# Squares for a group norm on GpSimd instead of ScalarE, and the norm's steps spread over more score steps

## The chip, the core and the metric

The kernel runs on one core of a Trainium2 chip. The core has TensorE (PE, matmuls into PSUM), VectorE (DVE), ScalarE (ACT) and GpSimd (POOL), which cannot read PSUM here, and the DMA queues of SyncE (SP). The engines run their own instruction streams and wait for each other through semaphores. The metric is the device time of one execution in microseconds, lower is better; the median of three runs before the change is 1218.32 us.

## The reference

One decoder layer on x of shape 4 x 1024 x 256: an RWKV-like attention with 16 heads of 16 channels, a cross attention over 154 context rows, and a mixture of 8 experts. The change touches only the end of the attention:

```python
y = _lion_attention(to_h(r), to_h(k), to_h(v), -jnp.exp(to_h(w)))
y = y.transpose(0, 2, 1, 3).reshape(Bn * Tn, Dn)
eps = 1e-05 * 64.0
yg = y.reshape(Bn * Tn, Hh, Kk)
mu = jnp.mean(yg, axis=-1, keepdims=True)
var = jnp.var(yg, axis=-1, keepdims=True)
yn = ((yg - mu) * jax.lax.rsqrt(var + eps)).reshape(Bn * Tn, Dn) * ln_w + ln_b
return yn.reshape(Bn, Tn, Dn) * g @ W_o.T
```

The kernel centres W_v ahead of time, so the mean of a head is zero and its variance is the mean of the squares.

## The kernel before

The four batches of the attention follow one another, then comes the expert stage, which is not touched. Within a batch the channels lie on the 128 partitions in two halves (c = 0, 1) and the 1024 tokens are in 8 tiles of 128 (t). A **score step** n = 8c + t computes all scores of one tile (`scores`, two PSUM units, steps Af and Ab), ScalarE copies both units to SBUF (L888), VectorE selects between forward and backward scores with a predicated copy (L1159), and TensorE multiplies them with the values two steps later (`values`, L616 to L626) into a PSUM bank that holds four tiles. After four tiles ScalarE copies the bank to y (`head_out`, L825).

The PSUM is shared out by lists: `unit_order` gives the three units in turn to the steps of all stages, `bank_order` the two banks. A step waits until the unit three places before it in the list has been drained. What stands in `score_steps` between two score steps thus takes a unit out of the ring.

The **group norm** of half c is: squares of y (`squares`, ScalarE, L870), sum per head (`variances`, TensorE, L634), square root (ScalarE, L895 or L876), reciprocal (VectorE, L1163 or L1141), spread over the channels (`spread`, TensorE, L640), and three VectorE operations (`gated`, L1131 to L1135: times the factor, affine, times the gate). Half 0 is done as a whole, as unit steps var0 and rs0, during the score steps of half 1; half 1 is done in two quarters of 512 tokens as bank steps var1a, rs1a, var1b, rs1b. `NORM_AFTER` says after which t of half 1 TensorE does each step. Half 1's factors are held as 64 partitions by 256 columns per quarter.

Behind the score steps comes the tail on TensorE, an order written out by hand: the first output product (`output`, L674) with both halves, the variance of the last quarter, the transposes of the context, the second output's first half, the key product, the last spread, the value product, the second output's second half, and the folded product of the cross attention. VectorE adds the residuals (L1150) and makes the statistics of the next norm.

Of the kernel before, what the change touches and what calls it, by code (L numbers as in the profile page):

```python
# [13 lines left out]
ALU = mybir.AluOpType  # L14
ACT = mybir.ActivationFunctionType
AX = mybir.AxisListType

P = 128
# [41 lines left out]
NORM_AFTER = {2: "var0", 4: "rs0", 6: "var1a", 8: "rs1a"}  # L60
# [17 lines left out]
VALUE_BANK_STEPS = [f"y{c}{h}" for c in range(NC) for h in range(2)] + ["var1a", "var1b", "rs1a", "ctx0", "ctx1", "rs1b"]  # L78
# [85 lines left out]
def attention(nc, unit, bank, cst, ones_bf, seen, e_at, e_valid, tokens, table, x, ctx, mask, const, vecs, mats,  # L164
              maa_w1, maa_w2, dec_w1, dec_w2, Wq, bo, wg, out):

    with ExitStack() as stack:
# [11 lines left out]
        eps = sb("eps", [P, 1])  # L179
        half_power = sb("half_power", [P, NT])  # L180
# [242 lines left out]
        def _(pe):  # L423
# [114 lines left out]
            def batch(b, more):  # L538
# [93 lines left out]
                def variances(o, quarters):  # L632
                    for g in quarters:
                        mm = pe.matmul(o[32 * g:32 * g + 32, 0:256], cv["heads"], sq[:, g * 256:(g + 1) * 256],  # L634
                                       start=True, stop=True)
                    return mm

                def spread(o, quarters):
                    for i, g in enumerate(quarters):
                        mm = pe.matmul(o[:, i * 256:(i + 1) * 256], cv[f"spread{g}"], rs, start=True, stop=True)  # L640
                    return mm

                def half_norm(step, h):

                    o = bank_is_free(pe, b, step)
                    what, ready = (variances, sq_ready) if step[0] == "v" else (spread, rs_ready)
                    pe.wait_ge(ready, b * 3 + h + 2)
                    what(o, (2 * h, 2 * h + 1)).then_inc(bank_fills(b, step), 1)

                for n in range(NC * NT + 2):  # L650
# [5 lines left out]
                    if step == "var0":  # L656
                        o = unit_is_free(pe, b, step)
                        pe.wait_ge(sq_ready, b * 3 + 1)
                        variances(o, range(4)).then_inc(fills(b, step), 1)
                    if step == "rs0":  # L660
                        o = unit_is_free(pe, b, step)
                        pe.wait_ge(rs_ready, b * 3 + 1)
                        spread(o, range(4)).then_inc(fills(b, step), 1)
# [25 lines left out]
                folded(b)  # L689
# [85 lines left out]
        def _(act):  # L775
# [43 lines left out]
            def batch(b, more):  # L819
# [46 lines left out]
                def squares(c, halves):  # L866
                    cols = slice(512 * halves[0], 512 * halves[-1] + 512)
                    for h in halves:
                        bank_is_drained(act, b, f"y{c}{h}")
# [781 lines left out]
```

## Time and profile before

| | |
|---|---|
| median of three runs | 1218.32 us (1217.48 to 1219.59) |
| the profiled execution | 1221.16 us, span 1219.4 us |
| PE, PEld busy | 986.6 us (81%), 750.7 us (62%) |
| DVE, ACT, POOL busy | 682.2 us (56%), 507.8 us (42%), 416.2 us (34%) |
| mean granted TensorE clock | 0.89 of full speed |
| attention, four batches | about the first 800 us of the span |

A row of the timeline has the start in us, the duration in us, the engine, the line, the operation with what it writes and reads, a count, and in brackets the idle time before it with its releaser. PE is TensorE's matmul, PEld its weight load. A float32 matmul shows as two rows in its count (a line that issues four shows x8). The table of stages ("windows") gives each engine's busy time between two times, and PEclk, the granted TensorE clock as a share of full speed; where a stretch reaches from step 8 to the second residual, its edges are the start of ScalarE's first copy of step 8 and of VectorE's second residual sum in that batch. One execution was profiled; its four batches are alike but for the clock.

### The profile page before, as it was taken

The numbers are of one execution on the slowest core, as the hardware profiler recorded it, in microseconds if no ns is written. First come the engines' busy times: TensorE is split into PE (matmuls) and PEld (weight loads), VectorE is DVE, ScalarE is ACT, GpSimd is POOL, SyncE is SP. The second block draws the span as 40 slices with busy tenths as digits, with TensorE's granted clock in tenths as the row PEclk, the third lists the DMA queues.
The fourth block names the chain that finished last, engine by engine and source line by source line (L and its number), as shares of the span: only waits on it lengthen the run. The fifth ranks groups of instructions, "written<-read, shape, count | busy, mean of one in ns | idle before, by whom it ended". The sixth has DMA issues, their size and how long they took to land. (4 is left out here: it accounts for less than half of the span.)

```text
span 1219.4 us, 20808 instructions
## 1 busy us (share of the span) xinstructions
PE 986.6 (81%) x8723; PEld 750.7 (62%) x8723; DVE 682.2 (56%) x1278; ACT 507.8 (42%) x662; POOL 416.2 (34%) x307
## 2 busy tenths in 40 slices
PE   4888787888787887877888876007999999999995
PEld 3445465635465535555535565005989989989985
DVE  5855568775668774568974564212434434444441
ACT  2256523148533147633247622014354354454450
POOL 2110011350011450011450010555778677677324
PEclk9887888799998787898888897558999999999998
DMA  6000011000021000010100002033245245145213
GB/s 210 1 1 2 2 61 50 21 1 3 2 61 67 4 1 3 2 61 32 39 1 2 2 22 70 1 91 109 54 94 135 42 102 134 41 105 130 27 18 35
DMA packets 48930, 55.92 MB, mean 46 GB/s; under 512 B 7633, under 2 KB 44486, under 8 KB 48710
## 3 DMA queue, kind: packets, MB, share of 16 engines
q1 hardware_dynamic: 32454, 37.67, 9.8%
q0 software_dynamic: 16384, 16.92, 8.3%
q8 instruction: 69, 1.13, 0.4%
q14 instruction: 23, 0.19, 0.1%
HBM read 36.49 MB, written 18.09 MB: 45 GB/s over the span
## 5 line engine op out<-in xcount | busy, mean ns | idle before, releaser
L1433 POOL DMA_INDIRECT out<-added,now_dest x64 | 133.7, 2089 | 69.1 <-DVE added L1575 53.2
L1459 PE MATMUL unit<-dn_hi,hid_hi 128*128 128x256 f32 x512 | 146.7, 286 | 0.0
L1461 PE MATMUL unit<-dn_hi,hid_lo 128*128 128x256 f32 x512 | 144.9, 283 | 0.0
L1460 PE MATMUL unit<-dn_lo,hid_hi 128*128 128x256 f32 x512 | 144.9, 283 | 0.0
L1592 DVE TENSOR_TENSOR hid_lo<-wide,hid_hi 128x1024 fp32r<-128x1024 f32 x64 | 78.3, 1225 | 106.0 <-ACT hid_hi L1526 106.0
L1525 ACT ACTIVATE wide<-unit 128x1024 f32<-128x1024 f32 x64 | 65.8, 1029 | 122.3 <-PE unit L1451 118.1
L1321 POOL MEMSET kf<- 128x1024 f32 x4 | 4.1, 1022 | 302.7 <-PE bank L626 302.7
L1449 PE MATMUL unit<-rows_hi,up_hi 128*128 128x512 f32 x256 | 101.0, 394 | 4.2 <-ACT hid_hi L1526 2.8
L429 PE MATMUL unit<-mixed,mat_t 128*128 128x512 f32 x192 | 95.8, 657 | 8.6 <-DVE kb L1108 4.4
L1450 PE MATMUL unit<-rows_lo,up_hi 128*128 128x512 f32 x256 | 100.7, 393 | 0.0
L1451 PE MATMUL unit<-rows_hi,up_lo 128*128 128x512 f32 x256 | 100.5, 393 | 0.0
L1460 PEld LDWEIGHTS unit<-dn_lo,hid_hi 128*128 128x128 f32 x512 | 98.3, 192 | 0.0
L1459 PEld LDWEIGHTS unit<-dn_hi,hid_hi 128*128 128x128 f32 x512 | 98.3, 192 | 0.0
L1461 PEld LDWEIGHTS unit<-dn_hi,hid_lo 128*128 128x128 f32 x512 | 98.3, 192 | 0.0
L1300 POOL DMA_INDIRECT table<-entry,slot_u x64 | 79.7, 1246 | 48.7 <-DVE slot_u L1036 30.4
L1291 POOL TENSOR_TENSOR rstd<-var,half_power 128x4 f32<-128x4 f32 x24 | 27.1, 1131 | 191.7 <-DVE var L971 191.7
L1415 POOL DMA_INDIRECT cell<-table,now_at x64 | 67.1, 1049 | 46.4 <-issue 17.4
L1420 POOL DMA_INDIRECT rows<-tokens,row x64 | 65.6, 1024 | 37.1 <-DVE row L1548 19.7
L429 PEld LDWEIGHTS unit<-mixed,mat_t 128*128 128x128 f32 x192 | 39.4, 211 | 61.6 <-issue 54.8
L1307 POOL TENSOR_TENSOR mixed<-mixed,xt 128x1024 f32<-128x1024 f32 x16 | 34.4, 2175 | 98.9 <-DVE mixed L1069 98.8
L1469 PE MATMUL bank<-cst,rows 128*128 128x128 f32 x128 | 20.1, 293 | 56.5 <-DMA rows<-tokens,row 56.5
L1526 ACT ACTIVATE hid_hi<-unit 128x1024 fp32r<-128x1024 f32 x64 | 65.3, 1020 | 0.0
(242 smaller groups left out, 2204.7 us busy)
## 6 DMA issues: line engine op xcount, KB each, us to landing
up_stage<-w_gate SPq DMA_DIRECT2D x8, 1024.0 KB, 5.8
dn_stage<-w_down SPq DMA_DIRECT2D x8, 1024.0 KB, 10.7
x_in<-x SPq DMA_DIRECT2D x4, 1024.0 KB, 5.3
out<-xb SPq DMA_DIRECT2D x4, 1024.0 KB, 4.5
tokens<-xn SPq DMA_DIRECT2D x4, 1024.0 KB, 4.5
decay<-mask SPq DMA_DIRECT2D x4, 616.0 KB, 4.2
q_wide<-mats SPq DMA_DIRECT2D x8, 256.0 KB, 6.5
out<-v_pad SPq DMA_DIRECT2D x1, 1024.0 KB, 7.4
```

Source lines behind the costliest of these rows:

```text
L429: mm = pe.matmul(o[:, a:z], lhs[c], rhs[c][:, a:z], start=c == 0, stop=c == len(lhs) - 1)
L1300: pool.indirect_dma_start(table, bass.IndirectOffsetOnAxis(slot_u[:, t, k:k + 1], 0), entry[:, t, k, :], None).then_inc(scattered, 16)
L1415: pool.indirect_dma_start(cell[:, t, :], None, table, bass.IndirectOffsetOnAxis(now_at[:, t:t + 1], 0)).then_inc(cell_loaded, 16)
L1433: pool.indirect_dma_start(out, bass.IndirectOffsetOnAxis(now_dest[k][:, t:t + 1], 0), added[k][:, t, :], None, compute_op=ALU.add).then_in ...
L1449: pe.matmul(o, lh, rh, start=i == 0, stop=False)
L1450: pe.matmul(o, lh, rl, start=False, stop=False)
L1451: mm = pe.matmul(o, ll, rh, start=False, stop=i == n - 1)
L1459: pe.matmul(o, hi, dn_hi[k][:, f, :], start=f == 0 and t == 0, stop=False, skip_group_check=True)
L1460: pe.matmul(o, hi, dn_lo[k][:, f, :], start=False, stop=False, skip_group_check=True)
L1461: return pe.matmul(o, lo, dn_hi[k][:, f, :], start=False, stop=f == NF - 1, skip_group_check=True)
L1525: act.activation(wide[f % 2][:], unit[f % 2][:], ACT.Gelu).then_inc(gelu_ready, 1)
L1592: dve.tensor_tensor(hid_lo[:, f, :], wide[f % 2][:], hid_hi[:, f, :], ALU.subtract).then_inc(hid_ready, 1)
```

## The change

The squares move from ScalarE to GpSimd, as a product of y with itself. The second square waits until var0 is drained, since the squares share one buffer. ScalarE takes the root of one column behind step 8, which loads the table there. Behind score step t of half 1 TensorE now does var0 (t = 2), rs0 (5 instead of 4), var1a (6) and, one step later, rs1a (9 instead of 8, which is behind the values of the last step instead of ahead of them). The reciprocal of half 0 is made in two pieces and its three VectorE operations are spread over three steps. The factors of a quarter lie on all partitions in 128 columns. The tail's order is new: each output matmul group waits only for the part of y that it reads, and key and value products follow the second output.

```diff
-NORM_AFTER = {2: "var0", 4: "rs0", 6: "var1a", 8: "rs1a"}
+NORM_AFTER = {2: "var0", 5: "rs0", 6: "var1a", 9: "rs1a"}
-VALUE_BANK_STEPS = [f"y{c}{h}" for c in range(NC) for h in range(2)] + ["var1a", "var1b", "rs1a", "ctx0", "ctx1", "rs1b"]
+VALUE_BANK_STEPS = [f"y{c}{h}" for c in range(NC) for h in range(2)] + ["var1a", "var1b", "rs1a", "rs1b", "ctx0", "ctx1"]
...
-                def variances(o, quarters):
-                    for g in quarters:
-                        mm = pe.matmul(o[32 * g:32 * g + 32, 0:256], cv["heads"], sq[:, g * 256:(g + 1) * 256],
+                def variances(o, a, n):
+                    for g in range(4):
+                        mm = pe.matmul(o[32 * g:32 * g + 32, 0:n], cv["heads"], sq[:, a + g * n:a + (g + 1) * n],
...
+                pe.wait_ge(yg_ready, b * 3 + 1)
+                output(0, 0)
+                half_norm("var1b", 1)
+                output(1, 0)
+                half_norm("rs1b", 1)
                 pe.wait_ge(yg_ready, b * 3 + 2)
-                output(0, 0)
                 output(0, 1).then_inc(fills(b, "o0"), 1)
-                half_norm("var1b", 1)
                 context(b)
-                output(1, 0)
-                key_or_value(b, "kx", "Wk")
-                half_norm("rs1b", 1)
-                key_or_value(b, "vx", "Wv")
                 pe.wait_ge(yg_ready, b * 3 + 3)
                 output(1, 1).then_inc(fills(b, "o1"), 1)
+                key_or_value(b, "kx", "Wk")
+                key_or_value(b, "vx", "Wv")
                 folded(b)
...
-                    if n == NT + 1:
-                        squares(0, (0, 1))
+                    if n == NT:
+                        act.activation(root[:], eps[:], ACT.Sqrt)
...
                     if n == NT + 3:
                         unit_is_drained(dve, b, "var0")
-                        dve.reciprocal(rs, sd).then_inc(rs_ready, 1)
+                        reciprocals(0)
                     if n == NT + 4:
+                        reciprocals(1).then_inc(rs_ready, 1)
+                    if n == NT + 5:
                         u = unit_is_full(dve, b, "rs0")
-                        gated(0, slice(0, S), u[:], drains(b, "rs0"))
+                        normalized(0, slice(0, S), u[:], drains(b, "rs0"))
+                    if n == NT + 6:
+                        dve.drain()
+                        affine(0, slice(0, S))
                     if n == NT + 7:
+                        dve.drain()
                         half_factors(0)
+                        gated(0, slice(0, S))
                 half_gated(0)
                 half_factors(1)
+                half_gated(1)
                 dve.wait_ge(rows_stored, b * 32 + 32)
                 residual(0)
-                half_gated(1)
                 norm_stats(xb, 0)
                 residual(1)
...
+            def squares(b, c, halves):
+                cols = slice(512 * halves[0], 512 * halves[-1] + 512)
+                for h in halves:
+                    bank_is_drained(pool, b, f"y{c}{h}")
+                if c:
+                    unit_is_drained(pool, b, "var0")
+                pool.tensor_tensor(sq[:, cols], y[:, c, cols], y[:, c, cols], ALU.mult).then_inc(sq_ready, 1)
...
+                squares(b, 0, (0, 1))
+                squares(b, 1, (0,))
+                squares(b, 1, (1,))
                 pool.wait_ge(av_done, b * NC * NT + NC * NT)
```

How the order moves, first on ScalarE from the second copy of step 8 on (the copies of scores write `mixed`, `scores` and `xt` by turns; `dx` holds the roots). Before:

```order
L888 COPY scores<-unit 128x1024
L888 COPY mixed<-unit 128x1024
L888 COPY scores<-unit 128x1024
L825 COPY mixed<-bank 128x512
L870 ACTIVATE xt<-mixed 128x1024
L888 COPY mixed<-unit 128x1024
L888 COPY scores<-unit 128x1024
L888 COPY xt<-unit 128x1024
L888 COPY scores<-unit 128x1024
L895 ACT_TABLE_LOAD
L895 ACTIVATE dx<-unit,eps 128x256
L888 COPY mixed<-unit 128x1024
```

After:

```order
L887 COPY scores<-unit 128x1024
L891 ACT_TABLE_LOAD
L891 ACTIVATE root<-eps 128x1
L887 COPY mixed<-unit 128x1024
L887 COPY scores<-unit 128x1024
L831 COPY mixed<-bank 128x512
L887 COPY mixed<-unit 128x1024
L887 COPY scores<-unit 128x1024
L887 COPY xt<-unit 128x1024
L887 COPY scores<-unit 128x1024
L894 ACTIVATE dx<-unit,eps 128x256
L887 COPY mixed<-unit 128x1024
```

The table load goes from behind step 11 to behind step 8, and the square (L870) is gone.

Then TensorE at the spread of half 0 (`unit<-dx,cst`), from the scores of step 12 on (`unit<-decay` are scores, the rows that write `bank` values). Before:

```order
L597 MATMUL unit<-decay,kb 128x256 x4
L597 MATMUL unit<-decay,kf 128x256 x4
L616 MATMUL bank<-qf,dx 32x128 x4
L621 MATMUL bank<-qb,dx 32x128 x4
L626 MATMUL bank<-mixed,v_pad 32x128 x4
L626 MATMUL bank<-scores,v_pad 32x128 x4
L640 MATMUL unit<-dx,cst 128x256 x4
L597 MATMUL unit<-decay,kb 128x256 x4
L597 MATMUL unit<-decay,kf 128x256 x4
```

After, from the values of step 10 on:

```order
L617 MATMUL bank<-qf,dx 32x128 x4
L622 MATMUL bank<-qb,dx 32x128 x4
L627 MATMUL bank<-mixed,v_pad 32x128 x4
L627 MATMUL bank<-scores,v_pad 32x128 x4
L598 MATMUL unit<-decay,kb 128x256 x4
L598 MATMUL unit<-decay,kf 128x256 x4
L617 MATMUL bank<-qf,dx 32x128 x4
L622 MATMUL bank<-qb,dx 32x128 x4
L627 MATMUL bank<-xt,v_pad 32x128 x4
L627 MATMUL bank<-scores,v_pad 32x128 x4
L641 MATMUL unit<-dx,cst 128x256 x4
L598 MATMUL unit<-decay,kb 128x256 x4
```

The spread stands behind the values of step 11 instead of step 10, one step of scores later.

And TensorE behind the last scores, from the last but one values (`bank<-xt`) to the products of keys and values (`unit<-qf,mat_t`); L674 is the output, L634 the variance, L640 the spread. Before:

```order
L640 MATMUL bank<-dx,cst 128x256 x2
L616 MATMUL bank<-qf,dx 32x128 x4
L626 MATMUL bank<-mixed,v_pad 32x128 x4
L626 MATMUL bank<-scores,v_pad 32x128 x4
L674 MATMUL unit<-mat_t,mixed 128x256 x8
L634 MATMUL bank<-xt,cst 32x256 x2
L465 MATMUL bank<-cst,ctx_s 128x128 x2
L465 MATMUL bank<-cst,ctx_s 128x26 x2
L674 MATMUL unit<-mat_t,mixed 128x256 x4
L429 MATMUL unit<-qf,mat_t 128x154 x4
L640 MATMUL bank<-dx,cst 128x256 x2
L429 MATMUL unit<-qf,mat_t 128x154 x4
```

After (output L679, variance L635, spread L641):

```order
L627 MATMUL bank<-mixed,v_pad 32x128 x4
L627 MATMUL bank<-scores,v_pad 32x128 x4
L641 MATMUL bank<-dx,cst 128x128 x4
L679 MATMUL unit<-mat_t,mixed 128x256 x4
L635 MATMUL bank<-xt,cst 32x128 x4
L679 MATMUL unit<-mat_t,mixed 128x256 x4
L641 MATMUL bank<-dx,cst 128x128 x4
L679 MATMUL unit<-mat_t,mixed 128x256 x4
L466 MATMUL bank<-cst,ctx_s 128x128 x2
L466 MATMUL bank<-cst,ctx_s 128x26 x2
L679 MATMUL unit<-mat_t,mixed 128x256 x4
L430 MATMUL unit<-qf,mat_t 128x154 x8
```

The spread of the third quarter stands behind the last values, every output group stands alone, the last variance comes after one group instead of two, and the key and value products come last.

## Rows read from the trace of the kernel before

**Rows 1.** Timeline, ScalarE, steps 8 to 15 of batch 1; columns as told above.

```profile
302.78 1.01 ACT L888 COPY xt<-unit 128x1024 f32<-128x1024 f32 x1 [0.41 <-PE unit L597]
...
305.16 1.01 ACT L888 COPY mixed<-unit 128x1024 f32<-128x1024 f32 x1 [0.45 <-PE unit L597]
...
307.67 1.06 ACT L870 ACTIVATE xt<-mixed 128x1024 f32<-128x1024 f32 x1
308.63 0.99 ACT L888 COPY mixed<-unit 128x1024 f32<-128x1024 f32 x1
...
311.90 1.01 ACT L888 COPY xt<-unit 128x1024 f32<-128x1024 f32 x1 [1.37 <-PE unit L597]
...
313.85 1.28 ACT L895 ACT_TABLE_LOAD   x1
315.14 0.47 ACT L895 ACTIVATE dx<-unit,eps 128x256 f32<-128x256 f32 x1
...
317.41 1.01 ACT L888 COPY mixed<-unit 128x1024 f32<-128x1024 f32 x1 [1.79 <-PE unit L597]
...
327.93 1.01 ACT L888 COPY mixed<-unit 128x1024 f32<-128x1024 f32 x1 [0.45 <-PE unit L597]
```

**Rows 2.** Timeline, TensorE and VectorE, the same steps.

```profile
303.58 0.28 PE L626 MATMUL bank<-scores,v_pad 128*32 128x128 f32 x2
...
303.93 0.71 PE L597 MATMUL unit<-decay,kb 32*128 32x256 f32 x8
...
304.74 0.74 DVE L1159 COPY_PREDICATED scores<-lower,scores 128x512 f32<-128x512 int32 x1 [0.18 <-ACT scores L888]
...
308.87 0.64 PE L634 MATMUL unit<-xt,cst 128*32 128x256 f32 x8 [0.46 <-ACT xt L870]
...
315.67 0.81 PE L597 MATMUL unit<-decay,kb 32*128 32x256 f32 x8 [2.68 <-ACT dx L895]
...
319.31 2.11 PE L640 MATMUL unit<-dx,cst 128*128 128x256 f32 x8
```

**Rows 3.** Timeline, TensorE and VectorE, the tail of batch 1.

```profile
335.81 5.80 PE L674 MATMUL unit<-mat_t,mixed 128*128 128x256 f32 x16 [0.58 <-DVE mixed L1135]
...
341.54 0.62 PE L634 MATMUL bank<-xt,cst 128*32 128x256 f32 x4
...
342.71 1.75 DVE L1141 RECIPROCAL dx<-dx 64x256 f32<-64x256 f32 x1 [6.96 <-ACT dx L876]
...
346.22 1.02 PE L640 MATMUL bank<-dx,cst 128*128 128x256 f32 x4
...
349.44 1.99 PE L674 MATMUL unit<-mat_t,mixed 128*128 128x256 f32 x8 [1.14 <-DVE mixed L1135]
...
351.48 1.22 DVE L1150 TENSOR_TENSOR xb<-x_in,unit 128x1024 f32<-128x1024 f32 x1
...
352.75 1.32 PE L429 MATMUL unit<-qf,wq 128*128 128x154 f32 x8 [1.32 <-DVE xb L1150]
```

**Rows 4.** Windows: step 8 to the second residual, four batches; then one stretch.

```profile
core 0: us, PE busy (x) PEld busy (x) DVE busy (x) ACT busy (x) POOL busy (x), PEclk, DMA share, GB/s
119.83:170.10 50.27, 40.29 (x492) 27.55 (x485) 27.30 (x40) 23.46 (x32) 0.95 (x1) 0.86 0.05 14
302.78:351.48 48.70, 39.13 (x492) 26.58 (x484) 27.24 (x39) 23.46 (x32) 0.95 (x1) 0.89 0.06 14
491.56:539.44 47.88, 37.64 (x492) 25.79 (x485) 27.25 (x40) 23.46 (x32) 1.09 (x1) 0.93 0.06 15
672.42:720.32 47.90, 37.67 (x492) 25.80 (x485) 27.29 (x39) 23.46 (x32) 1.09 (x1) 0.93 0.06 15
...
316.00:321.00 5.00, 5.00 (x55) 3.34 (x48) 2.88 (x3) 1.93 (x2) 0.00 (x0) 0.66 0.01 3
```

**Rows 5.** Timeline, GpSimd and VectorE, around two operations of GpSimd, batch 1.

```profile
226.76 4.30 POOL L1307 TENSOR_TENSOR mixed<-mixed,xt 128x1024 f32<-128x1024 f32 x2 [17.11 <-DVE mixed L1069]
...
229.04 2.05 DVE L1008 TENSOR_TENSOR entry<-et,esum 128x16 f32<-128x16 f32 x1
...
335.45 0.95 POOL L1321 MEMSET kf<- 128x1024 f32 x1 [70.48 <-PE bank L626]
```

More of the change, by code:

```diff
@@ L179, in attention @@
         eps = sb("eps", [P, 1])
+        root = sb("root", [P, 1])
         half_power = sb("half_power", [P, NT])
@@ L629, in values, with spread @@
                     mm.then_inc(av_done, 1)
-                def variances(o, quarters):
-                    for g in quarters:
-                        mm = pe.matmul(o[32 * g:32 * g + 32, 0:256], cv["heads"], sq[:, g * 256:(g + 1) * 256],
+                def variances(o, a, n):
+                    for g in range(4):
+                        mm = pe.matmul(o[32 * g:32 * g + 32, 0:n], cv["heads"], sq[:, a + g * n:a + (g + 1) * n],
                                        start=True, stop=True)
                     return mm
-                def spread(o, quarters):
-                    for i, g in enumerate(quarters):
-                        mm = pe.matmul(o[:, i * 256:(i + 1) * 256], cv[f"spread{g}"], rs, start=True, stop=True)
+                def spread(o, factors, n):
+                    for g in range(4):
+                        mm = pe.matmul(o[:, g * n:(g + 1) * n], cv[f"spread{g}"], factors, start=True, stop=True)
                     return mm
@@ L645, in half_norm @@
                     o = bank_is_free(pe, b, step)
-                    what, ready = (variances, sq_ready) if step[0] == "v" else (spread, rs_ready)
-                    pe.wait_ge(ready, b * 3 + h + 2)
-                    what(o, (2 * h, 2 * h + 1)).then_inc(bank_fills(b, step), 1)
+                    if step[0] == "v":
+                        pe.wait_ge(sq_ready, b * 3 + h + 2)
+                        mm = variances(o, 512 * h, P)
+                    else:
+                        pe.wait_ge(rs_ready, b * 3 + h + 2)
+                        mm = spread(o, rs[:, h * P:(h + 1) * P], P)
+                    mm.then_inc(bank_fills(b, step), 1)
                 for n in range(NC * NT + 2):
@@ L658, in batch @@
                         pe.wait_ge(sq_ready, b * 3 + 1)
-                        variances(o, range(4)).then_inc(fills(b, step), 1)
+                        variances(o, 0, 256).then_inc(fills(b, step), 1)
                     if step == "rs0":
@@ L662, in batch @@
                         pe.wait_ge(rs_ready, b * 3 + 1)
-                        spread(o, range(4)).then_inc(fills(b, step), 1)
+                        spread(o, rs, 256).then_inc(fills(b, step), 1)
                     if step in ("var1a", "rs1a"):
@@ L864, in batch @@
                                  u[:].rearrange("p (t i) -> p t i", i=P)).then_inc(drains(b, f"kt{d}{c}"), 1)
[L866 to L869, printed above, removed]
-                    act.activation(sq[:, cols], y[:, c, cols], ACT.Square).then_inc(sq_ready, 1)
                 def deviations(h):
                     step = ("var1a", "var1b")[h]
-                    rows = slice(64 * h, 64 * h + 64)
                     k = bank_is_full(act, b, step)
-                    act.activation(sd[rows, :], k[rows, 0:256], ACT.Sqrt, bias=eps[rows, :]).then_inc(bank_drains(b, step), 1)
+                    act.activation(sd[:, h * P:(h + 1) * P], k[:, 0:P], ACT.Sqrt, bias=eps[:]).then_inc(bank_drains(b, step), 1)
                 unit_is_drained(act, b, "r1")
@@ L895, in batch @@
                         act.activation(sd, u[:, 0:256], ACT.Sqrt, bias=eps[:]).then_inc(drains(b, "var0"), 1)
-                    if n == NT + 5:
-                        squares(1, (0,))
                     if n == NT + 7:
@@ L900, in batch @@
                 head_out(NC - 1, 1)
-                squares(1, (1,))
                 deviations(1)
```

23 lines of the change are left out of this document (14 added, 9 removed).

## The prediction

> **What bounds the kernel now.** The chain of waits comes first, and it says little here: it goes back only to the start of the expert stage, which the change does not touch. So the stage is read from the timeline of one batch. The engine shares of the page don't help either, since in the score steps no engine is full; what counts is who waits for whom. Call T(n) the start of ScalarE's first score copy of step n (0 to 15; the steps from 8 on are the second channel half). An undisturbed step takes 2.38 us: 302.78 to 305.16 [rows 1]. It is a ring: the first copy of step n frees the bank for the scores of n+1, and TensorE needs 1.23 us from the start of those (303.93) to the next copy (305.16) [rows 1, 2]. The reader should see that from step 9 on the ring no longer turns at this pace: ScalarE squares for 1.06 us, the variance step takes a bank out of the ring (3.27 us from 308.63 to 311.90), ScalarE loads a table for 1.28 us while TensorE waits for the square root (5.51 us to 317.41), and step 12 to 15 take 10.52 us. T(8) to T(15) is 25.15 us, where seven undisturbed steps would be 16.7 [rows 1].
>
> Behind step 15 comes a second chain, the tail [rows 3]: the gated first quarter releases 16 output matmuls (5.80 us), only then the variance of the last quarter (0.62), its root, its reciprocal (1.75), its spread, which waits behind other products until 346.22 (1.02), three VectorE operations until 349.44, the last output matmuls (1.99), and at 351.48 the second residual sum. From there VectorE runs on to the next norm, so what the tail costs goes into the batch. T(15) to the second residual is 23.55 us. The windows show T(8) to that residual for all four batches: 50.27, 48.70, 47.88 and 47.90, in sum 194.75 us [rows 4]. They also show the clock: 0.66 of full speed in 316 to 321, a stretch at the lower of the levels 1.2 and 2.4 GHz for most of it, right after TensorE had stood for 2.68 us [rows 2, 4]. The 16 output matmuls cost 0.36 each, the later eight 0.25 [rows 3]: the former ran at the lower level for the most part.
>
> **The change, the score steps.** The squares (1.06 and twice half of it) leave ScalarE. On GpSimd nothing ran between the second mix and 335.45, where it had been idle for 70.48 us [rows 5], so nothing queues ahead of them. Their price is bounded by ScalarE's 1.06 below and by GpSimd's elementwise operation on 1024 columns above, 4.30 for two, 2.15 each [rows 5]; I take 2.15, the same engine and form, and half for half the columns.
>
> Step 8 now holds the table load. Two copies end 1.95 after T (311.90 to 313.85), the load takes 1.28, and the root of one column lies between nothing and the 0.47 of 256 columns [rows 1]; with 0.2 it is T(9) = T(8) + 3.45. Step 9: two copies and a copy of the finished half, 2.45 to T(10). Step 10: the half is in SBUF about 2.5 after T(9). VectorE's second selecting copy of that step starts 1.96 and ends 2.69 after T (304.74 + 0.73 against 302.78) [rows 1, 2]. In the trace VectorE and GpSimd do not share freely: an operation of VectorE on 16 columns took 2.05 us, from 229.04 to 231.09, and GpSimd's pair ended at 231.06 [rows 5]. So I let the square start at 2.7, and it ends at T(9) + 4.85 = T(10) + 2.4. TensorE waits for it, then needs 0.64 for the variances [rows 2] and 1.23 for the next scores: T(11) = T(10) + 4.35, against 3.27 before. Here the move loses what ScalarE's 1.06 gave. Step 11: copies 1.95, root 0.47 without a load, 1.23, so T(12) = T(11) + 3.7 instead of 5.51. Step 12 is undisturbed, 2.4: the reciprocal in two halves (0.9 each, by proportion from 1.75 for 256 columns [rows 3]) fits behind the selecting copies of steps 11 and 12. Step 13 has the spread: TensorE is through with its values 1.1 after T (303.58 + 0.28 against 302.78), the spread takes 2.11, the scores 1.23 [rows 1, 2]: 4.45. Step 14 has the third variance, at most 0.62: 2.8. The sum is 3.45 + 2.45 + 4.35 + 3.7 + 2.4 + 4.45 + 2.8 = 23.6 us against 25.15: a small gain, most of it from the root without its load.
>
> **The change, the tail.** Selecting copies end 2.7 after T(15). The reciprocal now spans all partitions and half the columns, 0.9: 3.6. The values of step 15 are no longer behind the spread, so the last quarter is copied and squared early. Spread to 4.65, gating of the first channel half (1.22, like the residual sum of the same size [rows 3]) to 4.85. TensorE then runs output (1.99), variance, output, spread without a gap: 6.9, 7.4, 9.4, 10.45; root and second reciprocal (0.47 + 0.9 behind 7.4) are ready at 8.85 and hidden under the second output. Three operations on the last quarter, 2.2 (347.24 to 349.44): 12.65. Residual sum 1.22, statistics of the first half 2.0 (they fill 349.44 to 351.48): the second residual starts at 15.9, against 23.55. Its matmuls are done by about 15.2, so VectorE decides.
>
> What is late next: the key and value products now stand behind the last output matmuls. Two of them, each like the product of 352.75 (1.32) [rows 3], end at 17.8, and the folded product starts 1.9 after the second residual instead of 1.27: 0.65 is given back. Other edits cost nothing: VectorE's three operations on the first channel half, now one behind each of the steps 13, 14 and 15, hide beside the score steps, since TensorE takes a step's values two steps later, the mask load on SP's queue waits for the last values as before, which now come earlier; GpSimd's memset waits about 2 us for the last square where nobody needs it yet.
>
> Per batch 23.6 + 15.9 + 0.65 = 40.15, four times 160.6, against 194.75: 34.1 us saved. On the profiled execution's own 1221.16 that gives 1187.0. The median of the runs is 2.84 lower, so I forecast **1184**.
>
> **Two rules weighed.** The table load: rows show 1.28 us and the root right behind it [rows 1]. The Trainium skill (ScalarE: Activation LUTs, What ACT_TABLE_LOAD costs) adds a drain of about 1.38 us to each switch. By that the load in step 8 would cost 1.38 more in four batches, 5.5 us, and the sum would be 1190; the trace has no such gap. The shared port: the row of 2.05 us shows one engine standing still for the other. The Trainium skill (SBUF — State Buffer, Who interferes with whom) says it of a VectorE operation with two SBUF inputs against a GpSimd operation that reads SBUF: the second to issue is blocked to the end of the first. Without it the first square would start 0.2 earlier, and the sum would be 1183.
>
> **Rivals.** First, TensorE's clock. I have it at 2.4 GHz, as TensorE's longest gap in the steps shrinks from 2.68 us [rows 2] to some 1.4 (before the variances of step 10, and before the scores of step 12). If the clock falls all the same, in one of the two stretches: the tail's 32 matmuls and spreads at 0.36 instead of 0.25 cost 32 x 0.11 = 3.5 and some for the rest, 4 per batch, 16 in all: **1200**. In the steps it is about as much. Against it: the shorter gaps. If it falls in both, 32 us, the gain is gone: **1216**, no change.
>
> Second, the tail's gain is lost behind the last output, because the key, value and folded products and ScalarE's copies between them follow one another; with 2.5 per batch instead of 0.65: 7.4 more, **1191**. For it: VectorE reaches the scores of the cross attention with no slack.
>
> Third, slower: the lock. VectorE issues selecting copies in each step, and if GpSimd only starts its squares when VectorE pauses, TensorE waits for them at the variance step, in order, with all later scores behind it. Each us of delay is one us per batch. The point from which it decides is 34.1 / 4 = 8.5 us of delay per batch; with the lower clock that such a wait brings (8 per batch by the figures above) it is already 0.5. With 3 us of delay: 2.5 net per batch, **1228**. Against it: VectorE's pair takes about 1.5 of 2.38 us.
>
> Fourth, the change does not do what it says: the squares run late, the reciprocal does not shrink with its columns (0.9 more, twice per batch, both on the tail or near it). At 1.75 each, about 1.8 x 4 = 7 us: **1191**.
>
> **How the numbers follow.** Forecast, 1178 to 1190: 0.60. Lower clock in one stretch, 1190 to 1204: 0.17. Key products or reciprocal, about 1191: 0.12. Lower clock in both, 1204 to 1218: 0.06. Slower: 0.05. Below, the square's lower bound is 1.06 instead of 2.15, 4.4 us, with the small terms 1176; above, the range takes in the clock in one stretch. So 1176 to 1203. A measurement of this kernel tells about 0.2% (2.4 us) from no change. Faster by more than that: 0.92; within: 0.03; slower: 0.05.
>
> **What would show it.** Right: T(11) - T(10) above 4 us with TensorE waiting for GpSimd's square; T(12) - T(11) near 3.7; second residual about 16 us after T(15); a granted clock of 1.00 from step 10 to the residual. Wrong: a clock near 0.6 there, squares much longer than 2.15, or VectorE idle before the cross-attention scores.

## The result, and the profile after

| | before | after |
|---|---|---|
| median | 1217.9 us (1212.1 to 1219.6, 4 runs) | 1181.9 us (1175.4 to 1185.6, 4 runs) |
| the profiled execution, its span | 1221.16, 1219.4 | 1185.58, 1183.8 |
| step 8 to second residual, four batches | 194.75 | 152.28 |
| all the rest of the span | 1024.65 | 1031.5 |

The changed kernel takes 0.971 of the time (95% interval 0.965 to 0.976), 36 us less. ScalarE's busy time falls by 9 us (its share stays at 42%, as the span is shorter too), GpSimd's share grows from 34% to 37%:

```profile
PE 974.4 (82%) x8787; PEld 746.9 (63%) x8787; DVE 680.8 (58%) x1282; ACT 498.5 (42%) x654; POOL 434.5 (37%) x319
```

ScalarE's timeline of batch 1 after the change, from step 8 to step 15, answers to [rows 1]:

```profile
293.79 1.01 ACT L887 COPY xt<-unit 128x1024 f32<-128x1024 f32 x1 [0.41 <-PE unit L598]
...
295.74 1.28 ACT L891 ACT_TABLE_LOAD   x1
297.03 0.20 ACT L891 ACTIVATE root<-eps 128x1 f32<-128x1 f32 x1
297.14 0.99 ACT L887 COPY mixed<-unit 128x1024 f32<-128x1024 f32 x1
...
299.50 1.01 ACT L887 COPY mixed<-unit 128x1024 f32<-128x1024 f32 x1
...
303.53 1.01 ACT L887 COPY xt<-unit 128x1024 f32<-128x1024 f32 x1 [2.10 <-PE unit L598]
...
305.34 0.49 ACT L894 ACTIVATE dx<-unit,eps 128x256 f32<-128x256 f32 x1
307.12 1.01 ACT L887 COPY mixed<-unit 128x1024 f32<-128x1024 f32 x1 [1.29 <-PE unit L598]
...
309.50 1.01 ACT L887 COPY mixed<-unit 128x1024 f32<-128x1024 f32 x1 [0.45 <-PE unit L598]
...
313.92 1.01 ACT L887 COPY xt<-unit 128x1024 f32<-128x1024 f32 x1 [2.00 <-PE unit L598]
...
316.38 1.01 ACT L887 COPY mixed<-unit 128x1024 f32<-128x1024 f32 x1 [0.53 <-PE unit L598]
```

The load stands between the copies of two steps, and the next copy (297.14) starts 0.11 behind the root. The steps from 8 on take 3.35, 2.36, 4.03, 3.59, 2.38, 4.42 and 2.46 us, 22.59 in sum (25.15 before). The other engines in the same steps, against [rows 2]:

```profile
298.28 0.71 PE L598 MATMUL unit<-decay,kb 32*128 32x256 f32 x8 [1.24 <-ACT mixed L887]
...
299.69 1.89 POOL L1317 TENSOR_TENSOR xt<-mixed 128x1024 f32<-128x1024 f32 x1 [47.84 <-ACT mixed L831]
...
300.55 1.63 DVE L1162 COPY_PREDICATED mixed<-lower,mixed 128x512 f32<-128x512 int32 x1 [0.73 <-ACT mixed L887]
...
301.72 0.64 PE L635 MATMUL unit<-xt,cst 128*32 128x256 f32 x8 [1.35 <-POOL xt L1317]
...
305.88 0.71 PE L598 MATMUL unit<-decay,kb 32*128 32x256 f32 x8 [1.28 <-ACT dx L894]
...
310.79 1.97 PE L641 MATMUL unit<-dx,cst 128*128 128x256 f32 x8 [0.21 <-DVE dx L1126]
...
314.79 0.42 PE L635 MATMUL bank<-xt,cst 128*32 128x128 f32 x8
```

TensorE now waits for the copy behind the table load (1.24), for GpSimd's square ahead of the variances (1.35) and for the root (1.28); the one wait of 2.68 of [rows 2] is gone. VectorE's selecting copy at 300.55 takes 1.63 instead of 0.74 while the square runs, and holds up nobody, since TensorE stands for the square itself.

The tail of batch 1, TensorE, VectorE and one operation of GpSimd, against [rows 3]:

```profile
320.26 1.13 PE L641 MATMUL bank<-dx,cst 128*128 128x128 f32 x8 [0.47 <-DVE dx L1126]
321.25 1.99 PE L679 MATMUL unit<-mat_t,mixed 128*128 128x256 f32 x8
...
322.03 0.95 POOL L1340 MEMSET kf<- 128x1024 f32 x1
...
322.21 1.04 DVE L1136 TENSOR_SCALAR mixed<-mixed,vec 128x512 f32<-128x512 f32 x1
...
323.53 1.99 PE L679 MATMUL unit<-mat_t,mixed 128*128 128x256 f32 x8
...
324.07 0.95 DVE L1126 RECIPROCAL dx<-dx 128x128 f32<-128x128 f32 x1
...
325.36 1.05 PE L641 MATMUL bank<-dx,cst 128*128 128x128 f32 x8
...
328.47 1.21 DVE L1153 TENSOR_TENSOR xb<-x_in,unit 128x1024 f32<-128x1024 f32 x1
...
330.43 2.26 PE L430 MATMUL unit<-qf,mat_t 128*128 128x154 f32 x16
...
331.79 1.21 DVE L1153 TENSOR_TENSOR xb<-x_in,unit 128x1024 f32<-128x1024 f32 x1
...
333.06 1.32 PE L430 MATMUL unit<-qf,wq 128*128 128x154 f32 x8 [0.36 <-DVE xb L1153]
```

From the spread at 320.26 on TensorE runs through the outputs with no gap. The reciprocal (324.07) lies under the second output. Key and value products (330.43, both in one row) end at 332.69, ahead of the folded product at 333.06, which waits for VectorE as it did before. The first residual sum stands 12.09 behind T(15), the second 15.41 (23.55 before).

Windows of the changed kernel: step 8 to the second residual of the four batches, as [rows 4], then from there to step 8 of the next batch:

```profile
121.67:159.98 38.31, 33.44 (x505) 24.11 (x499) 26.82 (x40) 20.23 (x28) 5.54 (x5) 1.00 0.07 18
293.79:331.79 38.00, 33.12 (x503) 23.79 (x497) 26.74 (x40) 19.92 (x27) 5.38 (x4) 1.00 0.07 19
470.86:508.85 37.99, 33.12 (x503) 23.78 (x496) 26.72 (x41) 19.92 (x27) 5.38 (x4) 1.00 0.07 19
647.08:685.06 37.98, 33.12 (x503) 23.78 (x496) 26.71 (x40) 19.91 (x27) 5.38 (x4) 1.00 0.07 18
159.98:293.79 133.81, 110.77 (x1084) 72.02 (x1085) 100.30 (x215) 59.90 (x90) 36.49 (x26) 0.89 0.09 26
331.79:470.86 139.07, 116.66 (x1086) 77.22 (x1089) 100.27 (x216) 60.32 (x92) 37.01 (x26) 0.83 0.08 25
508.85:647.08 138.23, 114.66 (x1086) 75.68 (x1089) 100.51 (x216) 60.32 (x92) 36.89 (x26) 0.85 0.08 25
```

The stretches of the change run at a granted clock of 1.00 in all four batches (0.86 to 0.93 before). The same windows of the kernel before, between the batches, then its old tail in batch 2, and at the end its eight score steps ahead of step 8, in batch 1 and batch 0, which the change does not touch:

```profile
170.10:302.78 132.68, 109.80 (x1079) 73.25 (x1083) 100.02 (x216) 59.07 (x88) 36.55 (x26) 0.88 0.08 26
351.48:491.56 140.08, 115.30 (x1079) 76.15 (x1083) 100.31 (x216) 59.06 (x88) 36.69 (x26) 0.83 0.08 25
539.44:672.42 132.98, 109.28 (x1079) 70.74 (x1082) 100.21 (x216) 59.07 (x87) 37.23 (x26) 0.88 0.08 26
...
518.09:539.44 21.35, 16.13 (x152) 11.97 (x145) 12.09 (x22) 5.78 (x12) 1.09 (x1) 1.00 0.11 30
...
283.88:302.78 18.90, 16.01 (x319) 10.73 (x323) 12.99 (x23) 15.87 (x18) 0.00 (x0) 1.00 0.01 3
97.37:119.83 22.46, 19.58 (x318) 12.65 (x322) 11.40 (x16) 15.90 (x17) 0.00 (x0) 0.76 0.01 3
```

The same work of TensorE and ScalarE takes 18.90 us at a clock of 1.00 and 22.46 at 0.76. So the clock moves a batch by some 3.5 us outside the change. The old tail takes 21.35 at 1.00 (batches 2 and 3), and 23.55 and 23.89 below it. Between batches 2 and 3 the changed kernel ran at 0.85 and took 5.25 longer than before, which ran at 0.88 there. The stretches of the change save 42.5 us, the spans of these two profiles differ by 35.6: the rest of the span is 6.9 longer in this one execution, which was the slowest of its four (1185.58).

### The profile page after: what moved, and what is told of

Same layout as the page of the kernel before. It is cut to its first block and busy times, and to the rows that moved or that the text cites. A ratio compares the mean times of both kernels' runs of the same rounds, so it can differ in the third digit from the quotient of the medians.

```text
span 1183.8 us, 20952 instructions
## 1 busy us (share of the span) xinstructions
PE 974.4 (82%) x8787; PEld 746.9 (63%) x8787; DVE 680.8 (58%) x1282; ACT 498.5 (42%) x654; POOL 434.5 (37%) x319
## 5 line engine op out<-in xcount | busy, mean ns | idle before, releaser
L1317 POOL TENSOR_TENSOR xt<-mixed 128x512 f32<-128x512 f32 (+1 forms) x12 | 18.0, 1497 | 270.2 <-ACT mixed L831 270.2
L1594 DVE TENSOR_SCALAR added<-unit,now_gate 128x256 f32<-128x256 f32 x64 | 28.0, 479 | 66.2 <-PE unit L1480 66.2
```

## Experiments

Single times of one kernel spread by 5 us and more to either side, and the kernel before has medians from 1217.9 to 1224.1 in the comparisons of this document, so a ratio is to the kernel before in the same comparison. The profile's stretches are the sharper measure. "Steps" is T(8) to T(15), "tail" T(15) to the second residual.

**The squares back on ScalarE**, all else as changed.

```diff
...
+                    if n == NT + 1:
+                        squares(0, (0, 1))
...
+                    if n == NT + 5:
+                        squares(1, (0,))
...
+                squares(1, (1,))
...
-                squares(b, 0, (0, 1))
-                squares(b, 1, (0,))
-                squares(b, 1, (1,))
```

> The changed kernel with the three squares back on ScalarE, where they stood before; all else as changed. Theory (order): the squares' engine is worth next to nothing, since at step 10 TensorE waited 1.35 us for GpSimd's square. Steps 9 to 11 take 3.47 + 3.27 = 6.74 us as before instead of 2.36 + 4.03 = 6.39, the rest stays: T(8) to T(15) 22.9 us, T(15) to the second residual 15.4, about 1183 us. Rival (squares): freeing ScalarE is what brought the gain; then T(8) to T(15) goes back towards 25 and the time above 1192 us.

1182.23 us (1176.99 to 1185.89), ratio 0.965 (0.962 to 0.969). Steps 22.91, 23.61, 22.93 and 22.92, tail 15.4. T(9) to T(10) is 3.45 instead of 2.36, T(10) to T(11) 3.28 instead of 4.03. So the move of the engine, the change's headline, is worth 22.92 - 22.58 = 0.34 us per batch, 1.4 in all, less than these times resolve. In batch 1 the granted clock was 0.93, hence the 23.61. TensorE's wait ahead of the scores of step 11 in batch 1, and the same one in batch 2:

```profile
298.40 0.99 PE L598 MATMUL unit<-decay,kb 32*128 32x256 f32 x8 [1.18 <-ACT scores L893]
...
476.60 0.71 PE L598 MATMUL unit<-decay,kb 32*128 32x256 f32 x8 [1.17 <-ACT scores L893]
```

Behind the first wait the products take 0.99 and the granted clock is 0.50 from 298.8 to 302.0; behind its twin they take 0.71, and it stays at 1.00. The length of the wait alone doesn't tell whether the clock falls.

**The old order of the tail**, with the changed steps.

```diff
...
-                pe.wait_ge(yg_ready, b * 3 + 1)
+                pe.wait_ge(yg_ready, b * 3 + 2)
                 output(0, 0)
+                output(0, 1).then_inc(fills(b, "o0"), 1)
                 half_norm("var1b", 1)
+                context(b)
                 output(1, 0)
+                key_or_value(b, "kx", "Wk")
                 half_norm("rs1b", 1)
-                pe.wait_ge(yg_ready, b * 3 + 2)
-                output(0, 1).then_inc(fills(b, "o0"), 1)
-                context(b)
+                key_or_value(b, "vx", "Wv")
                 pe.wait_ge(yg_ready, b * 3 + 3)
                 output(1, 1).then_inc(fills(b, "o1"), 1)
-                key_or_value(b, "kx", "Wk")
-                key_or_value(b, "vx", "Wv")
                 folded(b)
...
-                half_gated(1)
                 dve.wait_ge(rows_stored, b * 32 + 32)
                 residual(0)
+                half_gated(1)
```

> The changed kernel with the old order behind the last values: both first output groups, then the last variance, context, second output, keys, last spread, values; VectorE's first residual sum ahead of the last gating. The spread of the third quarter stays behind the last values. Theory (order): T(15) to the second residual goes from 15.4 to about 20.5 us even at a granted clock of 1.00, steps stay at 22.6; about 1201 us. Rival (clock): the tail was slow because of the clock; with the clock at 1.00 it takes at most 17, about 1188 us.

1210.01 us (1206.84 to 1213.4), ratio 0.989 (0.985 to 0.992). Steps 22.58 in every batch, tail 24.12, 22.72, 22.72 and 22.73, so the old order costs 7.6 us per batch, 30 in all, what the clock does behind it included. The tail is 2.2 per batch longer than expected. TensorE's output in batch 1, and the windows behind its start:

```profile
330.56 5.41 PE L679 MATMUL unit<-mat_t,mixed 128*128 128x256 f32 x16 [2.69 <-DVE mixed L1138]
```

```profile
330.50:333.50 3.00, 2.94 (x9) 2.42 (x10) 0.01 (x1) 0.00 (x0) 0.00 (x0) 0.65 0.00 0
333.50:336.50 3.00, 2.82 (x17) 1.87 (x15) 0.00 (x0) 0.11 (x1) 0.00 (x0) 0.78 0.00 0
```

The first output now waits for the gated third quarter as well: 2.69 us, in which the new order runs the first group. In the 3 us behind the wait the granted clock is 0.65, and the 16 matmuls take 5.41 instead of twice 1.99: 1.43 of the 2.2 that the expected tail lacked. How much the order is worth at a clock of 1.00 is read from the run with the new tail alone, below.

**The root's table loaded where it is needed**, without the early root.

```diff
-                    if n == NT:
-                        act.activation(root[:], eps[:], ACT.Sqrt)
```

> The changed kernel without the root of one column at step 8, so the table load falls behind step 11 again. Theory (order): step 8 to 9 gets 1.0 us shorter and step 11 to 12 1.3 longer, clock stays at 1.00: T(8) to T(15) 22.9 us, about 1183 us. Rival (clock): with TensorE standing 2.6 us before step 12 its clock falls as before (0.87 to 0.93 over the steps), T(8) to T(15) 24.5 to 26 us and the time 1190 us or more.

1183.07 us (1176.2 to 1185.72), ratio 0.965 (0.962 to 0.969). T(8) to T(9) is 2.38 instead of 3.35, T(11) to T(12) 5.00 instead of 3.59: steps 23.05 in three batches, so the early load is worth 0.47. In the fourth, steps 24.20. So the wait of 2.69 is back in all four batches, and the clock fell in one of them only, where the rival had it fall as before. TensorE's wait for the root there, and the clock behind it:

```profile
654.94 0.71 PE L598 MATMUL unit<-decay,kb 32*128 32x256 f32 x8 [2.69 <-ACT dx L892]
```

```profile
655.00:657.00 2.00, 2.00 (x39) 1.28 (x43) 0.87 (x1) 0.82 (x1) 0.00 (x0) 0.84 0.03 8
657.00:659.00 2.00, 2.00 (x28) 1.47 (x24) 1.60 (x3) 1.10 (x2) 0.00 (x0) 0.50 0.00 0
```

**The new tail alone** on the kernel before: the tail's order and rs1a behind the last values; squares, load, spread and factors' layout stay as they were.

```diff
-NORM_AFTER = {2: "var0", 4: "rs0", 6: "var1a", 8: "rs1a"}
+NORM_AFTER = {2: "var0", 4: "rs0", 6: "var1a", 9: "rs1a"}
...
+                pe.wait_ge(yg_ready, b * 3 + 1)
+                output(0, 0)
+                half_norm("var1b", 1)
+                output(1, 0)
+                half_norm("rs1b", 1)
...
```

> The kernel before with the new tail alone: the spread of the third quarter behind the last values, each output group by itself with the variance after the first, keys and values last, VectorE's last gating ahead of the first residual sum. Squares, table load, reciprocals of 64 partitions by 256 columns and the steps stay as before. Theory (order): T(8) to T(15) stays at 25 to 26.5 us, T(15) to the second residual falls to about 17 (15.4 and two reciprocals longer by 0.8 each): about 22 us of gain, 1196 us. Rival (clock or squares): the tail stays above 20 us, gain under 8, 1210 us.

1195.05 us (1194.01 to 1199.2), ratio 0.976 (0.973 to 0.980): 28.7 less than the kernel before in this comparison (1223.77), where 22 were expected; the stretches save 25.8. Steps of batch 0, then of batch 3, and the tail behind it:

```profile
121.54:147.98 26.44, 21.42 (x346) 13.74 (x343) 15.16 (x19) 17.69 (x20) 0.00 (x0) 0.87 0.01 2
...
655.03:678.67 23.64, 18.63 (x346) 12.06 (x343) 15.14 (x19) 17.69 (x20) 0.00 (x0) 1.00 0.01 2
678.67:695.44 16.77, 15.04 (x147) 11.37 (x141) 12.02 (x22) 4.55 (x9) 0.95 (x1) 1.00 0.14 38
```

The old steps take 23.64 at a clock of 1.00 and up to 26.57 below it; the four are 26.44, 25.21, 26.57 and 23.64. So the new steps gain 23.64 - 22.58 = 1.06 by their order and up to 4 in all where the clock had fallen; it held in all 12 stretches with the changed steps (the changed kernel's two profiles and the old tail's), and fell in 7 of 8 with the old ones (here and before). The tail at 1.00 needs 21.35 in the old order, 16.77 in the new one with the old layout, and 15.41 in the changed kernel: with the old layout the order is worth 4.58 per batch at this clock. No run has the old order with the new layout at 1.00, so how the 7.6 divide between order and clock is known only so far.

**The spread one step earlier**, behind the values of step 10 as before, with the gating earlier as well.

```diff
-NORM_AFTER = {2: "var0", 5: "rs0", 6: "var1a", 9: "rs1a"}
+NORM_AFTER = {2: "var0", 4: "rs0", 6: "var1a", 9: "rs1a"}
...
-                    if n == NT + 4:
                         reciprocals(1).then_inc(rs_ready, 1)
-                    if n == NT + 5:
+                    if n == NT + 4:
                         u = unit_is_full(dve, b, "rs0")
...
```

> The changed kernel with the spread of half 0 at the place of before (behind step 12's scores instead of step 13's); its reciprocal is made in one go behind step 11 and the three VectorE operations each one step earlier. Theory (order): the reciprocal is ready 0.9 us after T(12), before TensorE is through with its values, so the 2 us of the spread only move from step 13 to 14 to step 12 to 13: 4.4 us there and 2.5 to 3 behind, T(8) to T(15) 22.6 us, the time within 3 us of 1182. Rival (spreading): taking one step more per stage is what keeps TensorE from waiting; then T(12) to T(14) grows by 1 us or more per batch and the time is 1186 or more.

1181.04 us (1178.93 to 1185.33), ratio 0.968 (0.964 to 0.971). The spread's cost moves from T(13) (4.42 to 2.38) to T(12) (2.38 to 4.16), step 14 takes 2.92 instead of 2.46; steps 22.78, tail 15.07, since the gating no longer stands behind step 15. The sum, 37.85, is 0.14 below the changed kernel's 37.99. Which step the spread follows decides next to nothing.

**The first square made twice**, the first time into a buffer that nobody reads: added work, to price a late square.

```diff
                 if c:
                     unit_is_drained(pool, b, "var0")
+                else:
+                    pool.tensor_tensor(extra[:, cols], y[:, c, cols], y[:, c, cols], ALU.mult)
```

> The changed kernel in which GpSimd makes the first square of each batch twice, the first time into a buffer that nobody reads. Theory (order): TensorE waits for the square in order, so T(10) to T(11) grows one for one, from 4.03 to 5.9 us; if the clock holds 7.5 us in all (1189), if TensorE's wait of some 3.2 us drops the clock 2 to 3 us more per batch (1197). Rival (slack): the square has slack behind the ring of banks, T(10) to T(11) stays below 4.6 us, the time at 1182 to 1184.

1195.23 us (1192.09 to 1202.84), ratio 0.979 (0.975 to 0.983). T(10) to T(11) grows from 4.02 to 7.71 in three batches and to 7.32 in one, where 5.9 was expected. TensorE's variances in batch 0, and a window behind them:

```profile
131.63 1.08 PE L636 MATMUL unit<-xt,cst 128*32 128x256 f32 x8 [3.65 <-POOL xt L1320]
```

```profile
132.00:134.00 2.00, 2.00 (x20) 1.21 (x16) 0.08 (x1) 0.00 (x0) 0.00 (x0) 0.50 0.00 0
```

The wait grows by 2.30 us, from 1.35 to 3.65, not by the 1.89 of one square: the second one takes 2.34, with two of VectorE's selecting copies beside it. The rest of the 3.69 is the lower clock (variances 1.08 instead of 0.64). A later square makes TensorE wait longer by the whole delay, and the clock fell in all four batches, in batch 0 already at 130.0, ahead of the end of the wait: steps 26.26, 27.58, 25.88 and 26.28, where 22.58 stood.

**The first square in two halves**, the first of them ahead of the copy of the second half to SBUF.

```diff
-                squares(b, 0, (0, 1))
+                squares(b, 0, (0,))
+                squares(b, 0, (1,))
...
```

> The changed kernel with the first square in two pieces of 512 columns: the first as soon as the first four tiles are copied (step 5), the second behind step 9. Theory (order): TensorE no longer waits beyond the ring, T(10) to T(11) falls from 4.03 to about 3.3 us, 3 us in all: 1179. Rival: the square of step 9 starts no earlier and the wait stays near 4.0; 1182.

1176.23 us (1173.69 to 1180.0), ratio 0.963 (0.960 to 0.967). TensorE waits 0.46 instead of 1.35 ahead of the variances (batch 0), T(10) to T(11) is 3.30, steps 21.86, tail 15.41: 0.73 per batch less.

```profile
126.79 0.64 PE L635 MATMUL unit<-xt,cst 128*32 128x256 f32 x8 [0.46 <-POOL xt L1317]
```

**The same, with the load behind step 10**, where ScalarE has time while TensorE is busy with the variances.

```diff
-                    if n == NT:
+                    if n == NT + 2:
                         act.activation(root[:], eps[:], ACT.Sqrt)
```

> As the kernel with the halved first square, and the root of one column (with the table load) behind step 10 instead of step 8. Theory (order): at step 10 ScalarE waits for the next scores anyway, so the load hides there: T(8) to T(9) 2.4 instead of 3.35 us, T(10) to T(11) about 3.45; T(8) to T(15) 21.1 instead of 22.6 us, 6 us in all: 1176. Rival (clock): the load at 10 holds TensorE up to where its clock falls, and the steps stay at 22.5 or more; 1182.

1178.92 us (1171.14 to 1183.01), ratio 0.965 (0.961 to 0.970). T(8) to T(9) falls to 2.38, T(10) to T(11) is 3.35, for the load lies where ScalarE waited for scores: steps 20.94, at a clock of 1.00, 1.64 less than the changed kernel, 6.6 us in all. The time shows less than that, and lies 2.7 above the run without this edit.

**These two and the changed kernel side by side**, to see whether the halved square beats it and where the 6.6 us go.

> The changed kernel as it is, beside the two kernels with the halved first square on one chip. Theory (what is left of a difference between stretches and span is TensorE's granted clock in stages that the change does not touch): the stretches step 8 to step 15 and step 15 to the second residual are again 22.6 and 15.4 us in all four batches at a granted clock of 1.00, and about 1182 us; the span less these stretches differs from the first profile by some us, with a granted clock under 1.00 in the stages around them. Rival (the change itself gives back 1.7 us per batch behind the residual): the time from the second residual to step 8 of the next batch is longer than before in every batch.

> The first square in two halves, beside the changed kernel on one chip. Theory: steps 21.86 instead of 22.59 per batch, tail 15.41, so 4 x 0.73 = 2.9 us less than the changed kernel, about 1179. Rival (the difference of the medians, 5.7 us, is the edit's own): 1176.

> The first square in two halves and the table load behind step 10, where TensorE waits for the square, beside the changed kernel on one chip. Theory: steps 20.94, tail 15.41, so 4 x 1.65 = 6.6 us less than the changed kernel, about 1175. Rival (what the shorter steps gain is given back by the clock in stages that come later, as its first run is 2.7 us above the kernel with the halved square alone): 1179 or more, with a granted clock under 1.00 for longer between the second residual and the next step 8.

| | median us | steps + tail, sum of four | rest of the span, both profiles |
|---|---|---|---|
| changed | 1180.0 (1176.07 to 1189.27) | 152.3 | 1031.5, 1035.2 |
| square halved | 1179.59 (1175.96 to 1183.44) | 149.4 | 1025.9, 1032.2 |
| load at 10, square halved | 1178.5 (1173.53 to 1183.19) | 145.7 | 1029.9, 1035.7 |

Ratios to the kernel before: 0.963 (0.960 to 0.966), 0.963 (0.960 to 0.965) and 0.962 (0.959 to 0.965). The stretches repeat to 0.1 us in sum, the rest differs by 3.7 to 6.3 us between two executions of one kernel. None of the three is told from another by its time; the 5.7 between the first medians was not the edit's. The third expectation's two times (1175, or 1179 and more) lie too close together for 1178.5 to decide between them. Of the first expectation, the stretches came as the theory has them; the gaps between batches are 133.83, 141.51 and 135.90 against 132.68, 140.08 and 132.98 before, so each was longer, as the rival says. Its price is not constant, though (1.1, 1.4 and 2.9 here, 1.1, -1.0 and 5.3 in the first profile), and with the halved square, which leaves the tail as it is, the first two gaps were 131.08 and 136.40, shorter than before. The clock was lower where the gaps were longest; at the same clock (0.88) the gap behind batch 0 was 132.68 before and 133.81 and 133.83 with the change, so about 1 us of a gap may be the change's own. The gap behind batch 0, with the halved square in its first run, then with the load behind step 10 in its second:

```profile
157.34:288.42 131.08, 108.69 (x1083) 70.97 (x1085) 100.19 (x215) 59.99 (x90) 38.50 (x27) 0.90 0.09 27
```

```profile
156.38:292.74 136.36, 115.03 (x1084) 74.29 (x1086) 100.38 (x215) 59.97 (x91) 38.34 (x27) 0.84 0.08 26
```

The same work takes 131.08 us at 0.90 and 136.36 at 0.84. That the fuller stretches make the clock fall more often later is open: it fits the shortest stretches, whose rest was among the longest, but the kernel with the spread earlier had 1026.0 of rest behind stretches of 151.7, and 13 profiled executions lie between 1024 and 1036 in all.

Beside the kernel before in this same comparison (1224.14) the changed kernel takes 44.1 us less, where the first comparison had 36.0. That is no less than the 42.5 of the stretches. The profiled executions of the changed kernel were the slowest of their runs both times (1185.58 of four, 1189.27 of six), so the 6.9 of the first profile isn't shown to be a price of the change.

## Why the prediction was right, and where it wasn't

The forecast of 1184 lies 2 us from 1181.9, and its direction held, as did its mechanism in the main: fewer waits ahead of TensorE, most of it in the tail. Its gains were put too small, though. The stretches of the change gained 42.5 us, where steps and tail alone give 36.8 and the forecast 34.1: the steps were put 1.0 per batch too long, the tail 0.4, and 0.65 was given back that did not come. That 34.1 is so near to the 36.0 of the first comparison is in part luck, since the one that followed measured 44.1.

By the batches that ran at a granted clock of 1.00 the 42.5 come apart: 18.3 are the order of the tail (21.35 to 16.77), 5.4 the rest of the tail (16.77 to 15.41), 4.2 the order of the steps (23.64 to 22.58). The other 14.5 are stretches in which the clock had fallen before and did not afterwards, 10.1 of them in the steps. The forecast holds that part as well, since it sets steps and tail at a clock of 1.00 against stretches that had run below it, but it does not name it among the gains.

**Score steps.** Forecast 3.45, 2.45, 4.35, 3.7, 2.4, 4.45, 2.8; measured 3.35, 2.36, 4.03, 3.59, 2.38, 4.42, 2.46. The largest misses are steps 10 and 14. The three terms of step 10 (2.4, 0.64, 1.23) add up to 4.27, not 4.35. The square takes 1.89 us, between the bounds of 1.06 and 2.15 and nearer to the upper one, and starts 2.55 behind T(9), not 2.7. The third variance takes 0.42 and costs a step 0.08, not the 0.4 that the sum had.

**"Here the move loses what ScalarE's 1.06 gave"** failed. The run with the squares on ScalarE is 0.34 per batch slower: GpSimd's square costs step 10 0.75 more and step 9 gets back 1.09. It is small either way, and the halved square shows that 0.89 of the wait of 1.35 was not the engine's but the size of the piece.

**"A small gain, most of it from the root without its load"** is half right. The order is worth 1.06, the load 0.47 of it, the squares 0.34; of the 0.25 left the place of the spread makes 0.20 (22.78 with the spread earlier), which the tail takes back. But before, the steps take 26.16 on the mean of four batches against 22.58: some 2.5 more came from the clock. That it holds because the wait of 2.68 is gone is not shown: with that wait back (the load where it is needed) it fell in one batch of four, and with the squares back on ScalarE also in one. Which of the edits keeps it up no run took apart. The comparison with 25.15 goes by batch 1 alone, where the clock fell late; the other three took 26.4 to 26.6, and they do stand in the 194.75 of the sum.

**Tail.** 15.9 was forecast, 15.41 measured (15.73 in batch 0). VectorE decides the end, as it says: residual sum and statistics take 3.32, and the second residual sum follows. What was over-counted is TensorE's run ahead of it: the rows of successive products overlap by 0.07 to 0.16, so the last spread starts 8.98 behind T(15), not 9.4. The old order with the new steps needs 22.7 to 24.1, so most of the tail's gain is the order, and part of that is the clock behind the wait of 2.69 that it avoids.

**The give-back of 0.65** did not come. The folded product starts 1.27 behind the second residual, before and after. Key and value products end at T(15) + 16.31, not 17.8: both take 2.26, not 2.64, and start at 14.05. So the second rival, with 2.5 per batch, falls too.

**Clock.** 1.00 in all four stretches, as forecast, so the first rival's two cases fall; the doubled square shows that they were real: with a wait of 3.65 the clock fell in all four batches, and the stretches are 15.7 us longer, 9.2 of them (four times 2.30) the longer wait itself. The price that the rival put on it, 4 per batch, was too high: the old tails of batches 1 and 2 lie 2.2 apart, and the doubled square's steps lose 1.6 beyond the longer wait. What the prediction lacked is the clock outside the change: 3.5 us for eight undisturbed steps, and rests of the span from 1024 to 1036 us, which is more than the 0.2% (2.4 us) that it allowed a measurement.

**The lock, third rival.** Beside the square a selecting copy takes 1.63 instead of 0.74, beside VectorE's gating the last square 1.53 instead of 1.06, and beside the memset of 322.03 an affine operation 1.04 instead of 0.55. None of the three is on the path: TensorE stands for the square anyway, or runs its outputs. The Trainium skill (SBUF — State Buffer, Who interferes with whom) has the second operation blocked to the end of the first; the copy's end, 0.6 behind that of the square (302.18 against 301.58), agrees. The table load: 1.28 us, the root 0.01 behind it and the copy right behind the root. The further drain of some 1.38 us of the Trainium skill (ScalarE: Activation LUTs, What ACT_TABLE_LOAD costs) shows in no row here, and the estimate of 5.5 us by it did not come; the measurement decides.

**The fourth rival** fell with its parts: the reciprocal of 128 columns takes 0.95 (0.9 forecast), and the squares start 0.07 to 0.15 behind the copies that they wait for (299.69, 312.00 and 320.55 in batch 1).

## What to carry to other kernels

In an in-order stream, let each group of products wait only for the part that it reads, and put the work of the next chain behind the last group: here the order of a dozen calls was worth 4.6 us per batch at a clock of 1.00 and 7.6 where the clock fell with the old order, the change of engine 0.34. Where stages lie at either clock, split a stretch's gain into order and clock by a batch that runs at 1.00, and read the stretches of all repetitions, not one. A gain in its own stretches and one between the spans of two single profiles can lie several us apart (42.5 and 35.6 here, 44.1 between medians); a difference of 3 us can't be told from the clock's play in the rest of this kernel, however many stretches agree.

## What the runs showed of the hardware that was not expected

- Around the same wait (1.17 and 1.18 us at the same place in two batches) the clock stayed at 1.00 once and fell to 0.5 right behind it the other time; with waits of 2.69 it stayed at 1.00 in three batches of one run and fell in the fourth. The length of a wait alone does not decide it; what else does, no run took apart.
- GpSimd's product of one tile with itself on 1024 columns takes 1.89 us, against 2.15 for its sum of two tiles in the trace of before; whether the operation or the second tile makes the difference, no run shows.
- Beside a memset by GpSimd, which reads nothing, VectorE's affine operation on 512 columns took 1.04 us instead of 0.55 in all four batches; with the squares on ScalarE, where the memset ends ahead of it, it took 0.55 in all four.
